# Moving every fourth product with C of a state-space scan to GpSimd

### What is the reference?

```python
delta = jax.nn.softplus(dt @ dt_proj_w + dt_proj_b)
A = -jnp.exp(A_log)

def step(h, inp):
    d_t, B_t, C_t, u_t = inp
    dA = jnp.exp(d_t[:, :, None] * A)
    dBu = (d_t * u_t)[:, :, None] * B_t[:, None, :]
    h = dA * h + dBu
    y = jnp.einsum('bds,bs->bd', h, C_t)
    return (h, y)
...
y = jnp.swapaxes(ys, 0, 1) + u * D
y = y * jax.nn.silu(res)
out = y @ out_proj_w
```

### What does the change do?

In every even state the second half's scan (d = 1) writes to a new SBUF tile `hs` of two buffers instead of writing back to `da`. VectorE leaves out that half's product with C. GpSimd makes it from `hs`, after its two products with B of the following odd state. The products of VectorE and of GpSimd are counted by separate semaphores. ScalarE's next exponential in that `da` buffer waits for the scan instead of for the product, and the reload of a quarter of `bc_all` waits for both engines.

```diff
+    ND_POOL = [(n, D2 - 1) for n in NS if n % 2 == 0]
+    ND_DVE = [k for k in ND if k not in ND_POOL]
...
+        hs = r.sb("hs", [P, 2, SEQ])
...
-        hc_ready = r.count("hc_ready", ND)
+        hc_ready = r.count("hc_ready", ND_DVE)
+        hc_pool_ready = r.count("hc_pool_ready", ND_POOL)
...
                         e.wait_ge(*hc_ready(b - 1, (QN * i + QN - 1, D2 - 1)))
                         e.sem_inc(passed, 1)
+                        e.wait_ge(*hc_pool_ready(b - 1, (QN * i + QN - 2, D2 - 1)))
+                        e.sem_inc(passed, 1)
...
                         e.wait_ge(*scanned(b, (n, d), 4))
                         e.tensor_tensor(dbu[:, s], du[:, par, d], bc_all[:, n // QN, 0, n % QN], ALU.mult).then_inc(dbu_ready.sem, 1)
+                    if n % 2:
+                        m, d = n - 1, D2 - 1
+                        e.wait_ge(*added(b, (m, d), 4))
+                        e.wait_ge(*scanned(b, (m, d)))
+                        e.tensor_tensor(hc[:, (2 * m + d) % 4], hs[:, (m // 2) % 2], bc_all[:, m // QN, 1, m % QN],
+                                        ALU.mult).then_inc(hc_pool_ready.sem, 1)
...
-                    e.wait_ge(*hc_ready(b, (n, d), 4))
+                    if (n, d) in ND_POOL:
+                        e.wait_ge(*scanned(b, (n, d), 4))
+                    else:
+                        e.wait_ge(*hc_ready(b, (n, d), 3))
                     e.activation(da[:, (2 * n + d) % 4], delta[:, par, d], ACT.Exp,
...
-                        e.tensor_tensor_scan(da[:, i % 4], da[:, i % 4], dbu[:, i % 4], 0.0, ALU.mult, ALU.add).then_inc(scanned.sem, 1)
+                        if (n, d) in ND_POOL:
+                            e.wait_ge(*hc_pool_ready(b, (n, d), 2))
+                        h = hs[:, (n // 2) % 2] if (n, d) in ND_POOL else da[:, i % 4]
+                        e.tensor_tensor_scan(h, da[:, i % 4], dbu[:, i % 4], 0.0, ALU.mult, ALU.add).then_inc(scanned.sem, 1)
                     for d in range(D2):
+                        if (n, d) in ND_POOL:
+                            continue
...
-                    e.wait_ge(*hc_ready(b, (n, d)))
+                    e.wait_ge(*(hc_pool_ready if (n, d) in ND_POOL else hc_ready)(b, (n, d)))
```

### What does the profiler show before the change?

How to read it: one execution, slowest core, us unless ns; L and a number is a source line. 1 busy time by engine, 2 the same in 40 slices (tenths; PEclk the granted TensorE clock), 3 DMA queues, 4 the chain that set the end, 5 groups by cost and what they waited for, 6 DMA issues and landing times. The chain is left out here.

```text
span 8494.7 us, 243140 instructions
## 1 busy us (share of the span) xinstructions
PE 6835.9 (80%) x92628; PEld 4768.7 (56%) x92628; DVE 5625.5 (66%) x11929; ACT 4984.1 (59%) x10706; POOL 4201.7 (49%) x3732
## 2 busy tenths in 40 slices
PE   5777999999999999999999499987888577633267
PEld 2325666666666666666666388874555333223245
DVE  6895776777677677777677367665666588745432
ACT  4545777777778777777777344435767554302122
POOL 4555665666666566666566244454444355430000
PEclk9888999999999999999999699998999788866578
DMA  3321111111111111111111200001000132331001
GB/s 125 121 96 52 41 38 51 38 40 51 40 38 52 41 38 48 42 40 46 44 40 40 70 5 5 5 5 29 15 23 15 40 125 121 137 79 57 21 0 30
DMA packets 234164, 413.22 MB, mean 49 GB/s; under 512 B 41944, under 2 KB 125360, under 8 KB 214128
## 3 DMA queue, kind: packets, MB, share of 16 engines
q1 hardware_dynamic: 225344, 377.76, 14.1%
q10 hardware_dynamic: 1584, 15.21, 0.4%
q0 software_dynamic: 6144, 5.25, 0.4%
HBM read 208.61 MB, written 32.18 MB: 28 GB/s over the span
## 5 line engine op out<-in xcount | busy, mean ns | idle before, releaser
L763 POOL TENSOR_TENSOR L0f_qr<-L0f_qs,L0f_table 128x512 f32<-128x512 f32 x776 | 990.5, 1276 | 459.0 <-ACT L0f_qs L804 356.3
L1018 PE MATMUL L0f_ring<-L0f_wqkv,L0f_hT 128*128 128x512 f32 x2324 | 1172.7, 610 | 42.2 <-ACT L0f_hT L799 37.5
L770 POOL TENSOR_TENSOR L0f_qr<-L0f_qr,L0f_m 128x512 f32<-128x512 f32 x776 | 985.7, 1270 | 162.2 <-issue 106.9
L834 ACT ACTIVATE L0f_scores<-L0f_scores,L0f_nmx,L0f_rn 128x64 f32<-128x64 f32 x3072 | 985.3, 401 | 132.2 <-DVE L0f_nmx L939 131.0
L1075 PEld LDWEIGHTS L0f_o<-L0f_pT,L0f_vmix 64*64 64x64 f32 x18480 | 759.2, 136 | 158.6 <-issue 135.7
L1075 PE MATMUL L0f_o<-L0f_pT,L0f_vmix 64*64 64x32 f32 x18480 | 801.5, 221 | 48.8 <-ACT L0f_pT L842 32.1
L1075 PE MATMUL L0f_o<-L0f_pT,L0f_vb 64*64 64x32 f32 x6160 | 750.8, 221 | 0.9 <-issue 0.8
L777 POOL TENSOR_TENSOR L0f_qr<-L0f_qr,L0f_rn 128x512 f32<-128x512 f32 x388 | 396.7, 1044 | 687.6 <-DVE L0f_rn L931 686.3
L908 DVE TENSOR_TENSOR L0f_m<-L0f_ring,L0f_table 128x512 f32<-128x512 f32 x776 | 524.0, 686 | 253.6 <-ACT L0f_qs L804 244.7
L1075 PEld LDWEIGHTS L0f_o<-L0f_pT,L0f_vb 64*64 64x64 f32 x6160 | 604.3, 137 | 0.9 <-issue 0.8
L916 DVE TENSOR_REDUCE L0f_ssq<-L0f_sq 128x8 f32<-128x512 f32 x776 | 509.7, 676 | 76.7 <-ACT L0f_sq L809 71.8
(11 more groups left out here) (538 smaller groups left out, 17144.5 us busy)
## 6 DMA issues: line engine op xcount, KB each, us to landing
L0f_vmix<-L0f_vb SPq DMA_DIRECT2D x768, 128.0 KB, 2.5
L0a_bc_all<-L0a_bc_rows SPq DMA_DIRECT2D x32, 2048.0 KB, 11.3
L2a_bc_all<-L2a_bc_rows SPq DMA_DIRECT2D x32, 2048.0 KB, 11.2
L0f_vmix<-L0f_vb SPq DMA_DIRECT2D x672, 64.0 KB, 2.0
L1f_vmix<-L1f_vb SPq DMA_DIRECT2D x96, 128.0 KB, 2.3
L0f_wqkv<-L_ffn_wqkv_dram SPq DMA_DIRECT2D x7, 1536.0 KB, 6.2
L2f_parts<-L2f_zero ACTq DMA_DIRECT2D x8, 1088.0 KB, 11.5
n_s<-mixer_out SPq DMA_DIRECT2D x32, 256.0 KB, 5.1
```

The lines of the kernel that those rows point to most:

```text
L763: e.tensor_tensor(rotated, qs[:, q % QN], spread(cos, 1, 8), ALU.mult).then_inc(cosed.sem, 1)
L770: e.tensor_tensor(rotated, rotated, m2[:, q % SN], ALU.add).then_inc(added.sem, 1)
L834: a = e.activation(s_ps[:, s, h, j], s_ps[:, s, h, j], ACT.Exp, bias=nmx[:, s, col:col + 1], scale=rn[:, tt, 2 * u, col:col + 1])
L1018: e.matmul(bank[:], hT[:, tt * P:tt * P + P], wqkv[:, layer % 2, col:col + 512], start=True, stop=True).then_inc(full, 1)
```

### What were the times without the change?

| what | value |
|---|---|
| time, median of 3 runs | 8491.79 us (8490.57 to 8493.28) |
| span of the profiled execution | 8494.7 us (its own time, apart from the span, is not listed) |
| TensorE busy over the span | 6835.9 us (80%) |
| VectorE busy over the span | 5625.5 us (66%) |
| ScalarE busy over the span | 4984.1 us (59%) |
| GpSimd busy over the span | 4201.7 us (49%) |
| 76 to 640 us, most of the states of `L0a`: TensorE, VectorE, ScalarE, GpSimd busy | 406.85, 498.52, 278.25, 331.39 us of 564 |
| 6817 to 7382 us, most of the states of `L2a`: the same | 415.15, 497.20, 278.40, 330.85 us of 565 |

### Faster or slower?

The kernel needs nearly the same time, 0.25% less.

The changed kernel takes 8470.02 us (median of 8 runs, 8463.67 to 8478.76) against 8492.91 us (8 runs, 8479.54 to 8496.31): ratio 0.9975, 95% interval 0.9964 to 0.9985. It is faster by 22.9 us; the forecast was 46.8 us.

What follows compares the result with a forecast made beforehand. VectorE was taken to set the pace of plain states. Gains of 37 us in fourteen sequences with a front beside them and 2 × 4.7 us in two without, about 46 us, gave 8,445 us, range 8,408 to 8,478.

Steps and rivals of the forecast that it cites:

- VectorE sets the pace: Plain states: VectorE has no idle time shown; one 0.59 us product fewer takes a pair from 6.86 to 6.27 us.
- GpSimd's products keep their length: Per pair of states: GpSimd's products with B have a median of 1.270 us, so five take about 6.2 us.
- VectorE's gain is lost while the next sequence's front runs: Beside a front, TensorE's additions and ScalarE's exponentials hold VectorE; 4 to 5 of 8 even states gain, about 46 of 76 us.
- GpSimd fits, nearly full: Per pair: five products just under VectorE's new period; products with B come about one scan ahead, so small delays have slack.
- The strongest way to the other side: Outside the front's waits: GpSimd products at 1.72 us, five need 8.6 us against 6.86; about 8,631 us; chance of slower 0.06.

### Why the prediction had the direction and missed the size

The forecast was a gain of 46.8 us, and 22.9 us were measured (ratio 0.9975, 0.9964 to 0.9985). **The main cause of the missing part: the fifth GpSimd product per pair of states moves GpSimd's products onto VectorE instructions that read two SBUF operands, and those take longer beside them (the step sizes `delta` 1.67 us in the median against 0.69).** They grew by 37 us over the two stages, a cost that the forecast put at nothing.

- *VectorE sets the pace, and one product fewer takes a pair of states from 6.86 to 6.27 us.* Right where no front of the next sequence runs beside the states: 6.26 us in the trace after.
- *GpSimd's products keep their length, and five fit into the pair.* Right about GpSimd: its new product has a median of 1.265 us, and VectorE's waits for it in the first stage rose only from 1.5 to 3.4 us.
- *VectorE's gain is lost while the next sequence's front runs; about 30 us of the possible 76 go.* Held in size, and the place is right. VectorE's waits for TensorE's additions rose from 19.4 to 34.5 us in the first stage and from 20.9 to 33.4 in the second, 27.6 us together. With the products of states 6, 8 and 10 put back on VectorE alone, 48 products, the two stages took 4.5 us more instead of 28, and the ratio to the kernel before was 0.9967. But the loss shows at TensorE: the wait for ScalarE's exponentials, which the prediction expected to lengthen too, stayed at 34.5 us in the first stage and 34.7 in the second (34.5 before).
- *GpSimd fits, nearly full, and a small delay has slack.* This step failed. It asked only whether GpSimd's results come in time, not which VectorE instructions GpSimd's later products would run beside, and so had no term for their growth. Between states VectorE makes the step sizes (`delta`), the gating (`yz`) and, in the first stage, squares for the norm (`sq`), each from two SBUF operands. Before, GpSimd was idle or nearly done at those places, because it waits for VectorE there. The product with C of state 12 fills that gap before `delta`, that of state 0 the one before `yz` and `sq`. In the first stage `delta` grew from 11.9 to 24.5 us, `yz` from 9.8 to 13.1, `sq` from 5.9 (4.1 and 1.8, both of its forms) to 11.7 (10.5 and 1.2); in the second `delta` by 12.6 and `yz` by 3.0: 37.3 us in all.
- *The strongest way to the other side: GpSimd's products lengthen beside busier SBUF traffic.* The right neighbourhood, the wrong victim. GpSimd's products with B went from 1.272 to 1.307 us on average; `delta` went from 0.69 to 1.67 us in the median. The 1.72 us taken for this case, GpSimd's longest product in the trace before, was itself such a meeting: it ran from 82.52 to 84.24 us, beside the one `sq` of that trace that took 1.79 us and not 0.68.

The rows of the kernel before that show this meeting; the 1.72 us product is the last of the six:

```profile
76.41 7.83 POOL L2100 TENSOR_TENSOR L0a_dbu<-L0a_du,L0a_bc_all 128x512 f32<-128x512 f32 x6 [31.74 <-DVE L0a_du L2209]
...
81.32 1.79 DVE L2199 SCALAR_TENSOR_TENSOR L0a_sq<-f 128x512 f32<-128x512 f32 x1
```

The sum for the two stages is −75.5 (128 products of 0.59) + 37.3 + 27.6 = −10.6 us; the traces show −15.9, so 5 us are changes that this sum leaves out. A direct count agrees: VectorE's busy time in the two stages fell by 40.5 us and its idle time rose by 24.6. The other 7 us of the measured 22.9 fall in stages whose code the change does not touch. The runs of one kernel scatter by 15 us, and such stages differ by as much without a change: with one GpSimd product more in the kernel before, they took 9.4 us less in the profiled execution (span 8498.7 us against 8494.7, with the two stages 13.4 us longer). Whether a part of the 7 us belongs to the change stays open. The two stages alone gained a third of the forecast; that the whole came near half of it is in part luck.

That the grown instructions are on the path, and not hidden, is shown from both sides. One product more on GpSimd, in the kernel before and with all else kept, made the kernel slower: ratio 1.0015 (1.0006 to 1.0024), with `delta` 8.5 us longer in the first stage and 8.4 in the second. And giving one product of each sequence back to VectorE, that of state 12, made the changed kernel faster: 0.9954 against 0.9975 of the kernel before, each with its own runs of that kernel, and `delta` was at its old time. With the products of states 0 and 12 given back, all three instructions were at their old times and the ratio was 0.9944.

The Trainium skill, page "SBUF — State Buffer", section "Who interferes with whom", says that a VectorE instruction with two SBUF inputs contends with a GpSimd instruction that reads SBUF, while one with at most one SBUF input, outside the modes that use both ports, does not. The trace agrees: `delta`, `yz` and `sq` grew, and `ty`, the scans and the products with C, each with one input in PSUM, kept their 0.74, 1.2 and 0.67 us beside the same GpSimd products. The norm's statistics of the second stage, which read one SBUF tile and nothing else, kept their time too (median 276 ns before, 271 after), though 28 of the 32 ran beside GpSimd. The trace also looks like waiting: the pair of `delta` ends 0.54 us after the last GpSimd product beside it (426.38 and 425.84 us), and 0.56 us after it in the kernel before with one product more. No run separates GpSimd's reads from its writes.

### What carries over to other kernels?

When work goes to GpSimd, its busy share and lead are only half of the question: list the VectorE instructions with two SBUF operands and see in the timeline which GpSimd instructions will newly run beside them. Then move only the pieces whose place is free: here six products per sequence gained twice what eight did. A lost slot of this kind is busy time of an unchanged instruction, so compare mean durations before and after, not only waits. And a product taken from an engine in a stretch where it soon waits for another one saves nothing there.

### What did the runs show of the hardware?

- A VectorE instruction with two SBUF operands that meets a GpSimd product takes longer, and how much depends on where it meets it: `delta` 1.67 us in the median against 0.69, `sq` 1.75 against 0.68, `yz` 1.68 against 1.23, with GpSimd's products 1.23 us apart.
- GpSimd loses time as well: four products that met `delta` took 5.39 us against 4.94 us elsewhere, two that met `yz` and `sq` 3.47 against 2.49.
- A scan that writes to SBUF instead of PSUM has a median of 1.196 us against 1.221 for the others in the same stage.
